# Message sums of a graph layer over the touched source segments only, and PE's adds ahead of its second layer

**Trace summary.** One profiled execution on the slowest core, in us unless ns is written; L12 is line 12 of the kernel. 1 busy time (PEld: TensorE's weight loads), 2 busy tenths in 40 slices (PEclk: granted clock), 3 DMA queues, 4 the chain that ended last, 5 costly groups with the idle time before them and its releaser, 6 DMA issues.

```text
span 1340.2 us, 33079 instructions
## 1 busy us (share of the span) xinstructions
PE 1028.9 (77%) x5842; PEld 686.8 (51%) x5843; DVE 1058.3 (79%) x2681; ACT 735.0 (55%) x2149; POOL 656.0 (49%) x598
## 2 busy tenths in 40 slices
PE   1899588878888878888888887888888815098895
PEld 1788465654444444444444444444444412098894
DVE  5675788887989988988899888998889986954523
ACT  1444234446787777777777877778677780000002
POOL 6600200007777787767777777777777732000000
PEclk9999989898999999999999999999999968598998
DMA  4455644441111111111111111111111211000000
GB/s 108 121 189 185 209 132 155 135 136 24 18 19 20 17 18 19 20 28 18 19 19 20 19 18 31 17 18 20 17 18 20 19 20 24 0 2 0 0 1 19
DMA packets 78530, 63.46 MB, mean 47 GB/s; under 512 B 47460, under 2 KB 67908, under 8 KB 78378
## 3 DMA queue, kind: packets, MB, share of 16 engines
q1 hardware_dynamic: 56158, 42.62, 11.2%
q0 software_dynamic: 17968, 18.58, 7.7%
q10 hardware_dynamic: 4380, 1.99, 0.6%
HBM read 37.75 MB, written 25.39 MB: 47 GB/s over the span
## 4 chain that ended last, share of the span: by engine, by line
PE 22%; issue 22%; DVE 18%; POOL 12%; DMA 10%; DVEq 7%; ACT 5%; ACTq 3%; SPq 1%; POOLq 0%
PE psum L908 9%; PE psum L820 6%; DMA low<-hidden_table,low 5%; POOL low L573 5%; POOL low L570 4%; PE psum L882 4%; DVE low L1067 3%; DVE low L1109 3%; POOL low L569 3%; ACT low L710 3%; DVEq L391 2%; DVEq L1067 2%; DVE low L1137 2%; DMA low<-node_table,low 2%; DVE low L1088 2%
## 5 line engine op out<-in xcount | busy, mean ns | idle before, releaser
L882 PE MATMUL psum<-low 128*128 128x384 f32 (+1 forms) x1044 | 416.0, 536 | 105.8 <-DVE low L1109 100.8
L1067 DVE TENSOR_SCALAR low<-iota_w,low,win_off 128x350 f16<-128x350 f16 x1120 | 341.1, 372 | 29.3 <-issue 24.6
L569 POOL DMA_INDIRECT low<-hidden_table,low x172 | 220.3, 1281 | 251.0 <-DVE low L1109 163.0
L710 ACT ACTIVATE low<-iota_w,low 128x128 f16<-128x128 f16 x840 | 263.9, 390 | 94.6 <-issue 94.1
L882 PEld LDWEIGHTS psum<-low 128*128 128x128 f32 x1044 | 191.3, 196 | 235.1 <-issue 189.6
L1109 DVE SCALAR_TENSOR_TENSOR low<-iota_w,low 128x1200 f32<-128x1200 f16 x174 | 255.8, 1470 | 6.1
L836 PE MATMUL psum<-low 128*128 128x350 f16 x1120 | 217.0, 326 | 39.2 <-DVE low L1070 33.3
L573 POOL DMA_INDIRECT low<-node_table,low x174 | 201.2, 1156 | 54.9 <-issue 41.5
L570 POOL DMA_INDIRECT low<-emb_table,low x174 | 186.4, 1072 | 53.0 <-issue 52.4
L836 PEld LDWEIGHTS psum<-low 128*128 128x128 f16 x1120 | 107.0, 102 | 113.1 <-DVE low L1070 45.3
L908 PE MATMUL psum<-low,big 128*128 128x144 bf16 x1875 | 123.4, 231 | 53.5 <-DVEq L1216 45.4
(11 more groups left out here) (205 smaller groups left out, 940.4 us busy)
## 6 DMA issues: line engine op xcount, KB each, us to landing
hidden_table<-big SPq DMA_DIRECT2D x75, 255.0 KB, 2.5
big<-in_edge_attr_dram SPq DMA_DIRECT2D x75, 195.3 KB, 2.6
low<-emb_table,low POOLq DMA_INDIRECT x174
low<-node_table,low POOLq DMA_INDIRECT x174
low<-near_lists SPq DMA_DIRECT2D x172, 2.0 KB
low<-hidden_table,low POOLq DMA_INDIRECT x172, 3.0
big<-in_edge_attr_dram SPq DMA_DIRECT2D x25, 78.1 KB
hidden_table<-big SPq DMA_DIRECT2D x25, 76.5 KB
```

The costliest lines, as they stand in the source:

```text
L569: gp.indirect_dma_start(rec[u], None, table, bass.IndirectOffsetOnAxis(ap=item[u][:, 0:1].bitcast(I32), axis=0)).then_inc(rec_in[u], 16)
L710: off = act.activation(off_l[:, e, :], iota_w[:, :P], ACT.Abs, bias=lo_sb[:, bass.ds(t + e, 1)], scale=-1.0)
L882: mm = pe.matmul(bk(bank, 0, (hi - lo) * H), hot_m[r], spread[r][:, lo:hi, :].rearrange("p b h -> p (b h)"), start=False, stop=False, skip ...
L1067: hot = v.tensor_scalar(hot_w[u % 2][e], iota_w[:, :WC], code[:, bass.ds(t + e, 1)], cols_of(win_off, w, 1), ALU.subtract, ALU.is_equal)
```

**Timings so far.**

| | before |
|---|---|
| median of 3 runs | 1351.18 us (1347.97 to 1358.21) |
| the profiled execution | 1342.01 us, span 1340.2 us |
| busy over the span | PE 1028.9 us (77%), VectorE 1058.3 (79%), ScalarE 735.0 (55%), GpSimd 656.0 (49%) |
| loop of passes and windows | about 300 to 1115 us of the span, 168 passes |
| spread product (L1109) | 174 instructions, 255.8 us |
| message matmuls (L882) | 1044 instructions, 416.0 us |

**Reference program.**

```python
gate = silu(edge_attr @ W1.T + b1) @ W2.T + b2
gate = gate + sum(emb[atom_z[src]] * (emb[atom_z[dst]] @ adaptW.T))
cw   = where(distances < 6.0, 0.5 * (cos(pi * distances / 6.0) + 1), 0)
msg  = gate * h[dst] * (cw * node_mult[dst])[:, None]
agg  = segment_sum(msg, src, N)            # <- the sums that the change is about
tot  = segment_sum(node_mult[dst], src, N)
x    = layernorm(h + layernorm(h + agg / clip(tot, 1e-8)) * gamma + beta)
# then T1 = L x, Tk = 2 L T(k-1) - T(k-2), out = sum_k Tk W_k + bias, layernorm(x + out)
# inputs: src random in 0..3124; distances uniform in 0..34.1, so that about one edge in 5.7 is nearer than 6
```

**Modification.** The 25 blocks are grouped into seven segments of four blocks (512 nodes, 192 columns). Ahead of the loop, TensorE and VectorE turn the sorted lists, take the largest and the smallest key of each pass, and leave in a row, for each pass, its first segment and how many it spans. In the loop VectorE and TensorE read that word into registers and loop over the segments of the pass: one product of 128x192 and one matmul of 192 columns for each, in place of one product of 128x1200 and three matmuls of 432, 384 and 384 columns. `hot_m` is made after the spread instead of before the message, the wait for a free `spread` buffer stands after the message and counts segments by a register, and TensorE adds the messages ahead of the second layer of the same pass.

```diff
-    BACK = 2
...
-    SEG = [(5, 0, 9), (6, 9, 17), (7, 17, 25)]
+    SB, NSEG = 4, -(-NB // 4)
+    SW = SB * H
+    KB = -(-LISTC // P)
...
-        spread = [low_part(NCH).rearrange("p (b h) -> p b h", b=NB) for _ in range(2)]
+        spread = [low_part(NSEG * SW).rearrange("p (b h) -> p b h", h=H) for _ in range(2)]
+        pass_row = low_part(KB * P + 2).bitcast(I32)[:1]
...
+        def seg_bank(g, n):
+
+            lo = 4 * 512 + g * 256
+            return psum[:, lo:lo + n] if isinstance(g, int) else psum[:, bass.ds(lo, n)]
...
+        def pass_range(eng, t, u):
+
+            word = eng.value_load(pass_row[0:1, bass.ds(t * U + u, 1)], min_val=8, max_val=8 * NSEG + NSEG - 1)
+            return eng.snap(word % 8, min_val=0, max_val=NSEG - 1), eng.snap(word // 8, min_val=1, max_val=NSEG)
+
+        def seg_of(g0, q):
+            return nc.s_assert_within(g0 + q, 0, NSEG - 1, skip_runtime_bounds_check_because="a range of segments ends at the last one")
...
-            pe.sem_inc(spread_summed, SUM0)
+            pe.sem_inc(spread_summed, 1)
...
+            for k in range(KB):
+                mm = pe.transpose(psum[:, 4 * 512 + k * P:4 * 512 + k * P + EP], keys[:EP, k * P:(k + 1) * P], ident[:EP, :EP])
+            mm.then_inc(keys_turned, 1)
+            pe.wait_ge(segs_ready, 1)
+            for k in range(KB):
+                mm = pe.transpose(psum[:1, 6 * 512 + k * P:6 * 512 + (k + 1) * P], segs[:, k:k + 1], ident[:, :])
+            mm.then_inc(segs_turned, 1)
...
             def add_messages(t, u):
 
                 r = u % 2
+                g0, n_segs = pass_range(pe, t, u)
                 pe.wait_ge(spread_made, t * U + u + 1 + MADE0)
                 pe.sem_inc(pe_tick, 1)
-                for bank, lo, hi in SEG:
-                    mm = pe.matmul(bk(bank, 0, (hi - lo) * H), hot_m[r], spread[r][:, lo:hi, :].rearrange("p b h -> p (b h)"), start=False, stop=False, skip_group_check=True)
-                mm.then_inc(spread_summed, 1)
+                with pe.Fori(0, n_segs) as q:
+                    g = seg_of(g0, q)
+                    pe.matmul(seg_bank(g, SW), hot_m[r], spread[r][:, bass.ds(g * SB, SB), :].rearrange("p b h -> p (b h)"),
+                              start=False, stop=False, skip_group_check=True).then_inc(spread_summed, 1)
 
             def turn(t, w):
                 for u in range(U):
                     turn_rec(t, u)
                     if w is not None:
                         count(w + u, u)
+                    add_messages(t, u)
                     second_layer(t, u)
-                    add_messages(t, u)
 
             with pe.Fori(0, PT) as t:
...
+            v.wait_ge(keys_turned, 1)
+            turned_k = psum[:, 4 * 512:4 * 512 + KB * P].rearrange("p (k e) -> p k e", e=P)[:, :, :EP]
+            v.tensor_reduce(ends_k[:, :KB], turned_k, AX.X, ALU.max)
+            then_wait(v.tensor_reduce(ends_k[:, KB:], turned_k, AX.X, ALU.min))
+            then_wait(v.tensor_copy(ends_ki, ends_k))
+            then_wait(v.tensor_scalar(segs_i, ends_ki, 10 + 7 + SB.bit_length() - 1, None, ALU.logical_shift_right))
+            then_wait(v.tensor_scalar(segs_n, segs_i[:, :KB], 8.0, 8.0, ALU.mult, ALU.add))
+            then_wait(v.scalar_tensor_tensor(out=segs, in0=segs_i[:, KB:], scalar=-7.0, in1=segs_n, op0=ALU.mult, op1=ALU.add))
+            v.sem_inc(segs_ready, 1)
...
+            v.wait_ge(segs_turned, 1)
+            v.memset(pass_row[:, 0:2], 8)
+            then_wait(v.tensor_copy(pass_row[:, 2:], psum[:1, 6 * 512:6 * 512 + KB * P]))
+            v.sem_inc(passes_ready, 1)
...
+            sum_need, sum_all = v.alloc_register("sum_need"), v.alloc_register("sum_all")
+            v.reg_mov(sum_need, 1)
+            v.reg_mov(sum_all, 1)
+
             def messages(t, u):
 
                 s, at = (u - 2) % U, (t if u > 1 else t - 1)
                 r = u % 2
+                g0, n_segs = pass_range(v, t, u)
                 v.wait_ge(ends_in[s], pass_in(at, s) * 32)
                 v.tensor_tensor_reduce(adapt_junk, drow[s][:, :EMB], erow[s], 1.0, 0.0, ALU.mult, ALU.add, adapt[s]).then_inc(v_chain, 1)
                 v.sem_inc(v_tick, 1)
-                v.wait_ge(spread_summed, t * U + u - BACK + 1 + SUM0)
-                v.tensor_scalar(hot_m[r], iota_w[:, :P], item[s][:, 2:3], rec[s][:, CWC:CWC + 1], ALU.is_equal, ALU.mult)
                 v.wait_ge(v_chain, (t * U + u) * 2 + 1)
                 v.sem_inc(v_tick, 1)
                 v.wait_ge(gate_copied, t * U + u + 1)
                 v.scalar_tensor_tensor(out=msg, in0=gate[s], scalar=adapt[s], in1=drow[s][:, EMB:], op0=ALU.add, op1=ALU.mult).then_inc(v_chain, 1)
                 v.wait_ge(v_chain, (t * U + u) * 2 + 2)
-                v.scalar_tensor_tensor(out=spread[r], in0=iota_w[:, :NB].unsqueeze(2).to_broadcast([P, NB, H]), scalar=item[s][:, 3:4],
-                                       in1=msg.unsqueeze(1).to_broadcast([P, NB, H]), op0=ALU.is_equal, op1=ALU.mult).then_inc(spread_made, 1)
+                v.sem_inc(v_tick, 1)
+                v.wait_ge(spread_summed, sum_need)
+                v.reg_mov(sum_need, sum_all)
+                v.reg_add(sum_all, sum_all, n_segs)
+                with v.Fori(0, n_segs) as q:
+                    g = seg_of(g0, q)
+                    v.scalar_tensor_tensor(out=spread[r][:, bass.ds(g * SB, SB), :], in0=iota_w[:, bass.ds(g * SB, SB)].unsqueeze(2).to_broadcast([P, SB, H]), scalar=item[s][:, 3:4],
+                                           in1=msg.unsqueeze(1).to_broadcast([P, SB, H]), op0=ALU.is_equal, op1=ALU.mult)
+                v.tensor_scalar(hot_m[r], iota_w[:, :P], item[s][:, 2:3], rec[s][:, CWC:CWC + 1], ALU.is_equal, ALU.mult).then_inc(spread_made, 1)
...
-                last = v.tensor_tensor(work[:, lo:hi, :], bk(bank, 0, (hi - lo) * H).rearrange("p (b h) -> p b h", h=H),
+            for g in range(NSEG):
+                lo, hi = SB * g, min(SB * g + SB, NB)
+                last = v.tensor_tensor(work[:, lo:hi, :], seg_bank(g, (hi - lo) * H).rearrange("p (b h) -> p b h", h=H),
```

More of the change, by code:

```diff
@@ L146, in gnn_program @@
         near_f = part(COLS)[:EP]
-        lists = part(LISTC)
+        keys = part(KB * P)
+        lists = keys[:, :LISTC]
         lists_i = part(LISTC).bitcast(I32)
@@ L190, in gnn_program @@
         packed = part(2)
+        ends_k = part(2 * KB)
+        ends_ki = part(2 * KB).bitcast(I32)
+        segs_i = part(2 * KB).bitcast(I32)
+        segs_n = part(KB)
+        segs = part(KB)
         row_f = part(256)
@@ L216, in gnn_program @@
         TAIL = 6 * NCH + 3 * NCH // 2 + 3 * STAGED * H // 2
-        ROOM = TAIL
+        ROOM = TAIL + 900
         low = sb("low", [P, ROOM])
@@ L344, in gnn_program @@
         spread_made = sem("spread_made")
+        keys_turned = sem("keys_turned")
+        segs_ready = sem("segs_ready")
+        segs_turned = sem("segs_turned")
+        passes_ready = sem("passes_ready")
         spread_summed = sem("spread_summed")
@@ L382, in gnn_program @@
         TOT0 = 3
-        SUM0, MADE0, STORED0 = 4, 3, 2
+        MADE0, STORED0 = 3, 2
         def more_turns(eng):
@@ L530, in _ @@
             then_wait(gp.tensor_copy(row_base, base_i))
-            then_wait(gp.memset(lists, 0.0))
+            then_wait(gp.memset(keys, 0.0))
             gp.sem_inc(cols_set, 1)
@@ L855, in _ @@
             pe.wait_ge(small_loaded, SMALL * 16)
-            for bank, lo, hi in SEG:
-                pe.matmul(bk(bank, 0, (hi - lo) * H), zeros_h[:, :P], zeros_h[:, :(hi - lo) * H], start=True, stop=False, skip_group_check=True)
+            pe.wait_ge(passes_ready, 1)
+            for g in range(NSEG):
+                pe.matmul(seg_bank(g, SW), zeros_h[:, :P], zeros_h[:, :SW], start=True, stop=False, skip_group_check=True)
             pe.wait_ge(silu_done, TURNS * NG + 2)
@@ L1169, in norm @@
                 then_wait(v.tensor_tensor(dst_t, dst_t, bc(stat_b[:, :]), ALU.mult))
-            v.wait_ge(spread_summed, n_more * U + PT * U + 2 + SUM0)
+            v.wait_ge(spread_summed, sum_all)
             v.wait_ge(tot_made, LAST_TOT + NB)
```

**Outcome.** Slower: a run takes 31.7% more time than it did.

| | before | after |
|---|---|---|
| median of 4 runs | 1354.05 us | 1782.03 us |
| ratio, 95% interval | | 1.317 [1.311, 1.322] |
| profiled execution, span | 1340.2 us | 1780.0 us |
| first to last spread product | 301.9 to 1125.7 us | 308.3 to 1556.7 us |
| start of the last filter matmul to the end of the span | 33.9 us | 44.8 us |

The change is far slower, and nearly all of it lies in the loop: from the first to the last product it takes 1248.4 us in place of 823.8 us, 7.17 us in place of 4.73 us for each of 174 passes. The loop starts 6 us later because of the setup. The projection behind the filter takes 10.9 us more: TensorE's granted clock is 0.55 in it, where it was 1.00.

The account below looks back on a forecast made before the run. The prediction took VectorE as fullest, 385 of 430 us, with no engine far from the period. It set 0.5 to 0.9 us a pass against 0.45 saved, summed 168 x 0.03 us plus 6 to 1362 us, range 1307 to 1405.

Parts of the forecast that it names:

- the ring: In the loop of passes, the gate now also waits for the adds; no size was given.
- TensorE's loop: TensorE's work in the loop falls from 2.37 to about 1.1 us a pass; not what is fullest.
- The products and the setup: VectorE's segment product takes 0.42 us, 2.4 a pass, saving 0.45 us a pass; setup ahead of the loop adds about 6 us.
- VectorE's register work: Exposed loop head 0.3 to 0.5 us, word and next window's head 0.1 to 0.2 us each: 0.5 to 0.9 us a pass.
- The sum: Over the whole kernel, 168 x 0.03 us plus 6 us of setup: about +11 us, 1362 us.
- The limit that the prediction saw in GpSimd: Three gathers at 3.5 us a pass, about 4.5 us with issue, would stop a gain at some 0.3 us a pass.

**Why the prediction was wrong: it priced the loops too low and left the ring without a price.**

**The main cause, as measured.** The change made the kernel 1.317 times as long (1354 to 1782 us) because VectorE and TensorE now load a word for each pass, and compute indices and branch for each segment, while nothing stands in their queues. With three fixed segments in every pass, unrolled, and so without these words, loops and register waits but with more arithmetic than the change, the kernel took 1420 us. With the loop given back to TensorE alone it took 1535 us; so TensorE's loop is worth 114 us (with the lower clock that came with it) and VectorE's 247 us, together 362 of the 428 us. The new order on TensorE is the second cause: with fixed segments it is worth 54 us (1420 against 1367 us), alone in the kernel before 105 us (ratio 1.080, 1.076 to 1.084), undone alone in the changed kernel 85 us (1697 us). The parts overlap, and their sizes depend on what else is in the kernel.

**The products and the setup (right).** The prediction took 0.42 us for a segment of 192 columns and 2.4 segments a pass, so a saving of 0.45 us a pass of VectorE's work. The trace has 423 ns and 417 products in 174 passes, 2.40. It put 6 us for the setup, and the loop starts 6.4 us later.

**VectorE's register work (the step that failed).** The prediction set 0.3 to 0.5 us for the exposed loop head and 0.1 to 0.2 us each for the word and the next window's head, 0.5 to 0.9 us a pass. Measured are 0.81 us before the first product, 0.25 us more between two products, and 0.91 us before the next window's one-hots, which the long product used to cover: with 2.4 segments, 0.81 + 1.4 x 0.25 + 0.91 = 2.1 us a pass. Of these, 0.22 us before the product and 0.17 us before the one-hots stand there with fixed segments too, so that some 1.7 us are the words, loops and register waits. It judged the price by a gap of 0.5 us in the timeline of the engine, which is a small head. The sequencer's own rows in the kernel before had the parts: 0.306 us for the load of a range, 0.2 us for each of two index computations.

The Trainium skill's page "Advanced Engine Details and Errata", section Control Flow Timing, gives about 108 ns for a compare-and-branch; VectorE's loop shows a median of 62 ns and TensorE's 207 ns. That section prices branches only; here the index computation (234 ns for each turn on VectorE) and the load of a pass's word (304 ns) cost more than VectorE's branch.

**The sum (below its own terms).** The prediction added 0.03 us a pass, although 0.5 to 0.9 us against 0.45 saved is 0.05 to 0.45. With the middle, 0.25 us, its terms give 1351 + 168 x 0.25 + 6 = 1399 us, and at most 1433. So the slip explains little of the miss.

**TensorE's loop (left out).** The prediction let TensorE's adds fall from 2.37 to 1.1 us a pass, and gave its loop no price because the engine was not the fullest. They took 2.6 us a pass, a segment every 0.8 us, after 0.69 us of head that the prediction did not have. With no slack left in the chain, this is time.

**The ring (named, not priced).** The prediction said that the gate would now also wait for the adds, and put no number on it. A pass is in fact a closed chain: product, adds, second layer, gate copy, message, next product, 7.3 us in a pass of the trace. Sums by engine could not find it: VectorE fell from 90% to 51% busy while the kernel grew by a third.

**TensorE's clock (a consequence more than a cause).** In the changed loop the granted clock stays at 0.51, 1.2 of 2.4 GHz most of the time. In the 10 us before the loop TensorE was busy 6.0 us and the clock was 0.84; in the next 10 us it was busy 5.9 us at 0.50. With three fixed segments in place of the loops the clock was 0.83 by itself. With twelve matmuls of zeros added to each pass it rose to 0.85 and the time fell by 41 us, to 1741 us. The added matmuls held up the adds by 0.17 us a pass, so the clock by itself may be worth up to 41 + 30 = some 70 us (an estimate). The segments still started 0.81 us apart in the median, as at half clock.

The Trainium skill's page "TensorE: Matmul & The Clock Gate", section Terms, takes the penalty as the throttled time times one minus the clock share: by it, an estimate of 1155 x 0.5 = 580 us for the stretch from 345 to 1500 us. The run with the added matmuls does not agree: raising the clock two thirds of the way gave back 41 us, or up to some 70 by the estimate above, since the array was not what limited.

**What the shorter products were worth (nothing).** With fixed segments and the old order the kernel took 1367 us, 1.010 times the one before. Of what the products saved VectorE, 0.3 us a pass came back as idle time: in 440 to 1110 us, ahead of the product it grew from 4.9 to 30.3 us, ahead of the message from 16.9 to 28.0, and ahead of the next window's one-hots from 0.1 to 21.8. In the kernel before, `hot_m` ran ahead of the message; what its move and the added wait in front of the product are each worth in time was not separated. The limit that the prediction saw in GpSimd did not bind here: its three gathers took 3.1 us a pass, where it had put 3.5, and it waited 96 of 670 us for lists.

**What to carry to other kernels.**

A loop with a trip count and addresses in registers is paid for on every engine that runs it, and its price is read from the sequencer's rows (loads, register operations, branches), not from the gaps of an engine that is busy: here 0.8 us of head and 0.25 us a turn beyond the work on VectorE, against 0.45 us saved. Work that is skipped must be worth more than that, or the count must be fixed. Before an order is changed, follow one value around a full pass and sum that ring; engine shares do not show it.

**What the runs showed of the hardware that was not expected.**

- In TensorE's loop, with one fp32 matmul of 192 columns a turn at addresses in registers, the turns started 0.81 us apart in the median, at a granted clock of 0.52 and of 0.85 alike. Three such matmuls, unrolled with fixed addresses, took 1.22 us in all at the full clock and 2.26 us at half.
- Its clock stayed at the lower level through nearly the whole loop (0.50 to 0.52 from 310 to 1560 us) although it was busy 302 of 430 us there; with fixed segments and the old order it was busy 297 of 430 us at 0.83. Twelve matmuls of zeros a pass brought the granted share to 0.85.
- From the start of the last filter matmul to the end of the span, the projection in it, the time was 44.7 to 44.8 us in five of the kernels and 33.9 us in three, with a granted clock of 0.55 or 0.56 in the projection of the five and 1.00 in that of the three. In the changed kernel the clock fell some 2 us after the first matmul there and stayed at 0.50 from 1741 to 1765 us, where TensorE was busy all the time. The kernel with the loop on TensorE alone has the same code there as the changed one and took 33.9 us.
